# High z, normed x and the transposed adjacency at other offsets in SBUF, with high z as the stationary operand of both y terms

### What does this kernel compute?

```python
h = relu(layernorm(x))                               # first layer
agg = einsum('bcn,bmn->bcm', h, att)                 # att from wq.h and wk.h
x = x + relu(einsum('oc,bcm->bom', adj, agg) + bm)   # adj is the (256, 256) weight
h = relu(layernorm(x))                               # second layer
z_l = einsum('bnd,ed->bne', h, W_lang)
z_g = einsum('bnd,ed->bne', h, W_grav)
# Gram matrices of the nodes: z_l.z_l^T (cosine) and z_g.z_g^T (distance)
K = w_l * K_l + (1 - w_l) * K_g
x = x + einsum('bnd,ed->bne', einsum('bnm,bmd->bnd', K, h @ W_V.T), W_O)
```

### Which lines change?

Unused arrays (`gap`) are put before and behind some operands, so that these lie at another byte offset in each partition and what comes after them keeps its offset modulo 512. `h1` and `z_hi` move by 320 bytes. The rows of `adj_t` take 1536 bytes in place of 1032, and its start moves by 352 bytes. Worked out from the order and sizes of the allocations, with each rounded up to 32 bytes: before, `h1`, `z_hi`, `z_lo`, `z_half` and `ht` have one remainder modulo 512, which lies 192 bytes above that of `w`; after, `h1` and `z_hi` have that of `w`, and every row of `adj_t` has that of `ht`. `z_hi` also serves as the weights' high part (`wv_hi`) while V and O are multiplied at the start. In `y_product` the first term has its two operands exchanged, so that both terms load `z_hi` as the stationary operand; the half matrix it makes is then transposed in that term, and the sum of the half and its transpose is the same.

```diff
+        def gap(name, size):
+            ctx.enter_context(nc.sbuf_tensor(name, [P, size // 4], F32))
...
-        adj_t_hi = sb("adj_t_hi", [P, CT, C + 2], F32R)
-        adj_t_lo = sb("adj_t_lo", [P, CT, C + 2], F32R)
+        gap("before_adj_t", 352)
+        adj_t_hi = sb("adj_t_hi", [P, CT, C + P], F32R)[:, :, 0:C + 2]
+        adj_t_lo = sb("adj_t_lo", [P, CT, C + P], F32R)[:, :, 0:C + 2]
+        gap("behind_adj_t", 224)
...
+        gap("before_h1", 320)
         h1_hi = sb("h1_hi", [P, CT, D], F32R)
         h1_lo = sb("h1_lo", [P, CT, D], F32R)
+        gap("behind_h1", 192)
...
+        gap("before_z_hi", 320)
         z_hi = sb("z_hi", [P, 2, DT, C], F32R)
+        gap("behind_z_hi", 192)
         z_lo = sb("z_lo", [P, 2, DT, C], F32R)
         z_half = sb("z_half", [P, 2, DT, C], F32R)
...
-                        nc.tensor.matmul(dst, z_lo[:, w, e, nodes], z_hi[:, w, e, :], start=n == 0, stop=False)
+                        nc.tensor.matmul(dst, z_hi[:, w, e, nodes], z_lo[:, w, e, :], start=n == 0, stop=False)
                         last = nc.tensor.matmul(dst, z_hi[:, w, e, nodes], z_half[:, w, e, :], start=False,
                                                 stop=n == DT - 1)
```

### What did one profiled run look like?

How to read it: one execution, slowest core, us unless ns; L and a number is a source line. 1 busy time by engine, 2 the same in 40 slices (tenths; PEclk the granted TensorE clock), 3 DMA queues, 4 the chain that set the end, 5 groups by cost and what they waited for, 6 DMA issues and landing times.

```text
span 168.5 us, 2884 instructions; the slowest of 8 cores (166.0 to 168.5 us)
## 1 busy us (share of the span) xinstructions
PE 161.3 (96%) x1081; PEld 146.2 (87%) x1081; DVE 141.9 (84%) x371; ACT 85.5 (51%) x149; POOL 22.3 (13%) x40
## 2 busy tenths in 40 slices
PE   6999999999999999999999999999999999999970
PEld 6998788899989989999889899998898999987660
DVE  0799999699999999999998989979999894159960
ACT  3388829778993525464925135625061546423200
POOL 1303263160030040011000400000004000020000
PEclk9999999999999999999999999999999999999998
DMA  5899501900000030000020000000020000000052
GB/s 125 269 318 282 182 12 24 257 32 6 0 0 4 3 122 0 0 4 2 0 106 22 0 0 0 4 0 0 9 118 4 0 0 4 0 0 0 0 204 49
DMA packets 3325, 9.10 MB, mean 54 GB/s; under 512 B 496, under 2 KB 752, under 8 KB 3312
## 3 DMA queue, kind: packets, MB, share of 16 engines
q1 hardware_dynamic: 3168, 8.91, 17.0%
q10 hardware_dynamic: 144, 0.00, 0.0%
HBM read 6.82 MB, written 2.10 MB: 53 GB/s over the span
## 4 chain that ended last, share of the span: by engine, by line
PE 87%; DVE 8%; issue 1%; POOL 1%; ACT 0%; POOLq 0%; DVEq 0%
PE bank L249 15%; PE bank L251 15%; PE bank L250 15%; PE bank L1105 13%; PE bank L1264 5%; PE bank L1231 5%; PE bank L1230 5%; PE bank L1265 4%; PE bank L1273 4%; PE bank L1288 2%; PE bank L1123 1%; DVE stats L699 1%; PE bank L1132 1%; PE bank L1134 1%; DVE msg L903 1%
## 5 line engine op out<-in xcount | busy, mean ns | idle before, releaser
L249 PE MATMUL bank<-ht_hi,w_lo 128*128 128x256 f32 x120 | 33.9, 282 | 0.0
L251 PE MATMUL bank<-ht_hi,w_hi 128*128 128x256 f32 x120 | 33.3, 277 | 0.0
L250 PE MATMUL bank<-ht_lo,w_hi 128*128 128x256 f32 x120 | 33.3, 277 | 0.0
L249 PEld LDWEIGHTS bank<-ht_hi,w_lo 128*128 128x128 f32 x120 | 22.6, 189 | 0.1
L250 PEld LDWEIGHTS bank<-ht_lo,w_hi 128*128 128x128 f32 x120 | 22.5, 188 | 0.1
L251 PEld LDWEIGHTS bank<-ht_hi,w_hi 128*128 128x128 f32 x120 | 22.5, 188 | 0.0
L531 ACT ACTIVATE z_hi<-bank 128x512 fp32r<-128x512 f32 x16 | 9.4, 589 | 12.0 <-PE bank L251 12.0
L1231 PE MATMUL bank<-z_half,z_hi 128*128 128x256 f32 x64 | 15.5, 283 | 0.0
L1230 PE MATMUL bank<-z_hi,z_lo 128*128 128x256 f32 x64 | 15.5, 283 | 0.0
L391 POOL TENSOR_TENSOR rstd<-var,minus_half 128x2 f32<-128x2 f32 x7 | 5.8, 822 | 62.2 <-DVE var L1038 61.9
L244 DVE TENSOR_TENSOR z_lo<-bank,z_hi 128x512 fp32r<-128x512 f32 x16 | 11.0, 685 | 3.2 <-ACT z_hi L531 2.9
(11 more groups left out here) (201 smaller groups left out, 416.4 us busy)
## 6 DMA issues: line engine op xcount, KB each, us to landing
xs<-in_x SPq DMA_DIRECT2D x3, 512.0 KB, 6.1
y_gram<-in_w_fold SPq DMA_DIRECT2D x2, 512.0 KB, 7.0
y_gram<-in_w_lang_t SPq DMA_DIRECT2D x2, 512.0 KB, 4.9
out_x<-x SPq DMA_DIRECT2D x2, 512.0 KB, 2.8
out_x<-x SPq DMA_DIRECT2D x3, 256.0 KB, 2.6
xs<-in_x SPq DMA_DIRECT2D x2, 256.0 KB, 4.0
lang_grav<-in_w_fold SPq DMA_DIRECT2D x1, 512.0 KB, 9.0
x<-in_w_fold SPq DMA_DIRECT2D x1, 512.0 KB, 10.1
```

The costliest lines, as they stand in the source:

```text
L249: nc.tensor.matmul(dst, lhs_lo, rhs_hi, start=(begins and n == 0), stop=False)
L250: nc.tensor.matmul(dst, lhs_hi, rhs_lo, start=False, stop=False)
L251: last = nc.tensor.matmul(dst, lhs_hi, rhs_hi, start=False, stop=(ends and n == len(pairs) - 1))
```

### How long did it take before?

| | before |
|---|---|
| time, median of 3 runs | 169.6 us (168.75 to 170.46) |
| the profiled execution: slowest core / fastest core, span | 168.5 us / 166.0 us |
| TensorE matmuls (PE), busy | 161.3 us, 96% of the span, 1081 instructions |
| weight loads (PEld), busy | 146.2 us, 87% |
| VectorE (DVE), busy | 141.9 us, 84% |
| ScalarE (ACT), busy | 85.5 us, 51% |
| z_product and other `product` calls with w, 128x256 | 3 lines of 120 matmuls, mean 277 to 282 ns |
| y_product (L1230, L1231), 128x256 | 64 + 64 matmuls, mean 283 ns each |
| features (L249 to L251 with adj_t), 128x258 | 3 x 20 matmuls, mean 283 to 291 ns; 24 on L1288, 12 on L1299 to L1309 |
| granted TensorE clock of the slowest core | 0.997 of full speed |

### What happened to the run time?

The kernel now needs 0.61% less time.

| | before | after |
|---|---|---|
| time, median | 170.31 us (11 runs) | 168.45 us (11 runs, 168.16 to 169.12) |
| ratio of the times | | 0.9939, 95% interval 0.9915 to 0.9962 |
| profiled execution: slowest / fastest core, span | 168.5 / 166.0 us | 167.1 / 165.2 us |
| from the features of the second turn to VectorE's last instruction, median of 8 cores | 128.69 us (128.65 to 128.73) | 128.24 us (128.19 to 128.48) |
| from VectorE's last instruction to the end of the span, median of 8 cores | 2.89 us (2.32 to 4.81) | 2.38 us (2.32 to 3.68) |

Some executions before were disturbed and are left out of the ratio; that is why it is nearer to 1 than the two medians. The last two lines cut the span in two.

The account below looks back on a forecast made before the run. TensorE was taken to bound the kernel, with 87% of the chain of waits. y_product's 0.8 us and the features' 0.4 and 0.1 us made 1.3 us, of which 1.1 us would remain: 168.5 us, range 167.1 to 170.0.

Parts of the forecast that it names:

- TensorE bounds the kernel: Whole kernel: 87% of the chain of waits is TensorE's work, so shorter matmul steps come through almost whole where it isn't waiting.
- Place sets the step: y_product and features: given z_product's pair of operand remainders, 192 bytes apart modulo 512, they take z_product's pace, 0.1135 us a step.
- The rival: z_product runs at 0.118 us elsewhere with nothing moved, so other engines' traffic may set the pace; nothing gained, no chance given.
- y_product's term: y_product in all graphs: 128 matmuls, each 6 ns shorter, save 0.8 us.
- The features' term: Features: 60 + 12 matmuls after the first turn at 114.4 instead of 120.0 ns save 0.4 us; the first turn's 24 perhaps 0.1.
- What the end keeps: Last stretches, where VectorE's work stands in the chain (8% in all): they keep some of 1.3 us, leaving 1.1 us.
- The way to a slower kernel: z_product: high z written at the weights' remainder disturbs weight loads, 360 matmuls times 6.5 ns, 2.3 us; without the gain 171.9 us.

### Why was the prediction right in size and half wrong in its reasons?

The forecast was 168.5 us, and 168.45 us was measured; a gain of 1.1 us was forecast, and 1.0 us came (ratio 0.9939, 0.9915 to 0.9962). The main cause is that the stationary operand of y_product, high z, now lies where the weights of z_product lie, at byte offset 352 modulo 512 in each partition in place of 32: its matmuls follow each other every 0.113 to 0.118 us instead of every 0.119 to 0.120 us. That takes 0.63 us out of y_product and 0.45 us out of the work, the time from the second turn's features to VectorE's last instruction (128.69 us before, 128.24 us after, median of the cores). With y_product's part of the change alone, the work fell by 0.62 us and the time by 0.30% (0.11% to 0.49%). The other half of the gain lies behind the work and is not the one that the prediction counted on.

**TensorE bounds the kernel, and a shorter step comes through almost whole: right.** When only the weights were moved, by 192 bytes, to the remainder modulo 512 of the turned nodes that they multiply, z_product's steps became 1.90 us longer in all, the work 1.92 us longer, and the time rose by 1.24% (0.38% to 2.09%).

**Place sets the step: right, but not as a distance between two operands.** The prediction read the quick pace of z_product as that of a pair of remainders, 192 bytes apart. With high z moved but low z loaded as weights in every second matmul, steps alternated between 0.113 us (weights at remainder 352) and 0.120 us (weights at remainder 32), with the moving operand that streams meanwhile at an equal remainder both times. What fits z_product and y_product in every other run is the place of the stationary operand alone; in that one kernel it leaves y_product of the second graph, and on six cores of the third, at a mean of 0.120 us, unexplained. The exchange of the operands by itself changed nothing (ratio 0.9998, steps of 0.119 to 0.120 us); it matters only because the array that was moved has to be the one that is loaded: the new places with the old order of operands took 0.18 us out of y_product instead of 0.63 us.

The Trainium skill's page "TensorE: Matmul & The Clock Gate", in "Step-by-step: what each phase is for", says "Loading the next tile's weights doesn't steal SBUF read bandwidth from the running matmul." In this case's traces the load does show in the running matmuls: moving only the weights took the step from 0.1135 and 0.118 us to 0.120 us. Whether it acts through read bandwidth no run here shows.

**The rival, that position is not the cause and other engines' traffic sets the pace: not borne out.** Moving the weights alone changed every stretch of z_product. The observation behind the rival stands: at one and the same place z_product runs at 0.113 us in one stretch and at 0.118 us in the next, before and after, and what chooses between them was not found.

**y_product's term, 0.8 us: mis-sized, 0.63 us.** The third graph's y_product (on two cores the second's too) fell on that other pace of 0.118 us. With y_product's part of the change alone all four graphs went at 0.113 us, and the term was 14.84 - 14.07 = 0.77 us.

**The features' term, 0.4 to 0.5 us: the step that failed.** The prediction expected z_product's pace in the features too, since the change gives them z_product's pair of remainders. The features of the last three graphs took 7.01 us before and 7.04 us after. With the two columns for wq and wk left out, 256 columns in place of 258, the same places gave 0.113 to 0.118 us a step instead of 0.120 us; at the old places 256 columns still took 0.119 us. So the new places of normed x (`h1`) and the adjacency (`adj_t`) were worth something only with 256 columns, and with 258 the move brought nothing. The prediction scaled the quick step of 256 columns by the number of columns, 113.5 x 258 / 256 = 114.4 ns; no row of before showed 258 columns at the quick place, and after the change they took 0.120 to 0.121 us a step there.

**What the end keeps: 0.2 us lost was forecast, and 0.18 us (0.63 - 0.45) were, elsewhere.** The prediction put the loss in the last stretches; most of it, 0.15 us, went at the start of the third turn, where the first graph's gain ended in a wait for VectorE's low part of `u` (the product of the nodes with the combined V and O weights) before the next features.

**The way to a slower kernel: it did not occur.** High z is written at the weights' remainder while z_product runs, and z_product took 43.17 us before and 43.19 us after.

**Why the total still came out.** In part by luck: the missing features' term was made up behind the work. In the profiled executions the slowest core before ended 4.8 us after VectorE's last instruction, where a load of instructions ran into its last store; after, the slowest ended 3.7 us after it. That execution before was a long one, but over more of them the sign holds: the slowest core's span had medians of 167.1 and 167.5 us over 19 and 17 executions before and of 166.5 us over 11 after. These 0.6 to 1.0 us are more than the work's 0.45 us. That the change brings the rest about is not shown: with its new places and the old operand order the work was as long as before (128.64 against 128.69 us), yet the time was 0.69% longer (0.34% to 1.05%), with such loads late in the span, before the last store had landed, on five of eight cores. 0.45 us is what the traces of the work bear out.

### What carries over to other kernels?

Where matmuls of 256 columns follow each other with new weights each time, compare the steps of the stages in the trace: a stage that runs 5% slower at the same shape may differ only in where its stationary operand lies, and an unused array in front of it is a cheap test. Move the operand that is loaded, and do not count on the gain at another width: here 256 columns gained and 258 did not. Only two places of the stationary operand were compared in long stretches here, offsets 32 and 352 modulo 512; which others are quick, and whether the pattern repeats every 512 bytes or sooner, is not shown. Judge a change of half a microsecond by a stretch inside the trace that agrees from core to core, since the landing of the last stores alone scatters by more.

### What was unexpected in the hardware?

- The step of a 256-column matmul took few values: 0.113 us, 0.118 us, or 0.119 to 0.120 us. At remainder 32 of the stationary operand it was 0.119 to 0.120 us. With every stationary operand of a stretch at 352 it was 0.113 or 0.118 us for the whole stretch, and changed at the transposes between two stretches; moving other operands made the stretches trade places. What chooses between the two was not tried. By the Trainium skill's page "TensorE: Matmul & The Clock Gate", section "Wait — 56ns, not 53.3ns?", 256 columns are estimated at 256 / 2.4 + 2.5 = 109 ns; the shortest steady pace here was 113 ns at a granted clock of 1.000 of full speed.
- Matmuls of 512 columns showed the reverse, and less of it. High z's array also holds the stationary operand of the product of V and O at the start; where both neighbouring matmuls load it, the median of some 55 steps was 0.229 to 0.231 us in each of the four kernels that keep it at 32 and 0.233 to 0.234 us in each of the four that move it to 352. The place that is quick for 256 columns was the slower one there.
- In the 64 core profiles of the eight kernels, a load of 16 KB of instructions started while the last store was under way in six, and there the store landed 3.5 to 4.3 us after its issue; in the other 58 it took 1.8 to 2.7 us.
